# The down weights' ternary steps moved from pass two to the last pass of an adaLN block

### Which function is being tuned?

```python
def _weight_quant(w):
    scale = 1.0 / jnp.clip(jnp.mean(jnp.abs(w)), 1e-05)
    return jnp.clip(jnp.round(w * scale), -1.0, 1.0) / scale
def _act_quant(x):
    scale = 127.0 / jnp.clip(jnp.max(jnp.abs(x), axis=-1, keepdims=True), 1e-05)
    return jnp.clip(jnp.round(x * scale), -128.0, 127.0) / scale
def _bitlinear(x, w):
    return jnp.einsum('bsi,oi->bso', _act_quant(x), _weight_quant(w))
def _L0_ffn_ref(x, w_gate, w_up, w_down):        # 4096x1024, 4096x1024, 1024x4096
    gate = jax.nn.silu(_bitlinear(x, w_gate))
    return _bitlinear(gate * _bitlinear(x, w_up), w_down)
...
x = x + ga * _L0_attn_ref(h, ...)                # attention, then fc -> gelu -> proj
h = _layernorm(x, axis=-1) * (1 + cb) + sb
x = x + gb * _L0_ffn_ref(h, w_gate, w_up, w_down)
```

### What was edited?

The 64 ternary steps of the down weights leave pass two and its `prep` buffers. In pairs 1 to 9 of the gate and up pass the original float32 blocks are loaded into three new buffers (`prd`), ScalarE multiplies and rounds them in place (`d_round`), DVE clamps them into `dq` (`d_clamp`), GpSimd makes the differences as before, and `dq` and `dt`, now two buffers each, are stored from there. In pass two the sums get chunks 0 to 7 with the modulation rows in chunks 2 and 4, and chunks 8 to 14 have only gate and up blocks, four of each in turn. The broadcast load of the gate row (`gbt`) moves from the start of the gate and up pass to its last pair. DVE's row statistics of the next tiles (`y_stats`) move behind the second `e_sum` of a pair.

```diff
 
     bg = [[] for _ in range(NP)]
     stats = [("stat", w, b) for w in range(3) for b in range(64)]
-    ud = [("tern", w, b) for w in (1, 2) for b in range(64)]
+    ut = [("tern", 1, b) for b in range(64)]
     gq = [("tern", 0, 8 * (r + 4 * (y // 2)) + cc + 4 * (y % 2))
           for r in range(4) for cc in range(4) for y in range(4)]
-    NFIRST = 74
-    tern = ud[:NFIRST]
-    rest = ud[NFIRST:]
+    tern = []
     for m in range(16):
-        tern += gq[4 * m:4 * m + 4]
-        tern += rest[len(rest) * m // 16:len(rest) * (m + 1) // 16]
+        tern += gq[4 * m:4 * m + 4] + ut[4 * m:4 * m + 4]
     CT = NP - 2
-    CS = (CT + 1) * 6 // 16
-    MODC = [CS + 1, CS + 3]
+    CS = (CT + 1) // 2
+    MODC = [2, 4]
     for m in range(2):
         bg[MODC[m]].extend([("mod", m + 1, kc * 2 + hf) for kc in range(8) for hf in range(2)])
 
...
             bg[c].extend(steps[done:upto])
             done = upto
 
-    share(stats, list(range(CS + 1)), [5] + [10] * CS)
+    share(stats, list(range(CS + 1)), [5] + [5 if c in MODC else 10 for c in range(1, CS + 1)])
     tch = list(range(CS + 1, CT + 1))
-    share(tern, tch, [6 if c in MODC else 10 for c in tch])
+    share(tern, tch, [5] + [10] * (len(tch) - 1))
     bgflat = [st for c in range(NP) for st in bg[c]]
     bgbase = [0]
     for c in range(NP):
...
 
         lo, hi = bgbase[c], bgbase[c + 1]
         n = hi - lo
-        if c == 0:
+        if c in (0, CS + 1):
             cut = [0, 0, 0]
         elif c in MODC:
             cut = [0, 4, 16]
...
         cut += [cut[2] + rest // 4, cut[2] + rest // 2, cut[2] + 3 * rest // 4, n]
         return [range(lo + cut[i], lo + cut[i + 1]) for i in range(6)]
 
-    DM0 = 2
+    DM0 = 1
     NG = 2 * NT
     LN0 = 2 * NX + 2 * NP
     VA0 = 4 * NX + 2 * NP
-    TT0 = 64 * 16
     PQ = {(0, 0): 1, (0, 2): 2, (0, 1): 3, (1, 0): 4, (1, 2): 5, (0, 3): 6, (1, 1): 7, (1, 3): 8}
+
+    NPRD = [16 * len([q for q in range(len(bgflat)) if q % 3 == b]) for b in range(3)]
+    NST = [16 * stored[sl] for sl in range(4)]
+    DSRC = dr["dT"].rearrange("(q w e) m -> q e w m", w=128, e=2)
 
     def w_after(i, x):
         return 7 * NG + 7 * i + ORDER7.index(x) + 1
...
                         m, y = g_group(b)
                         if y != 1:
                             to = scr_g7[m % 4, :, (GB11, None, GB21, GB22)[y], m // 4, :]
-                    elif w == 1:
+                    else:
                         to = scr_u8[b % 8, :, b // 8, :]
-                    else:
-                        to = scr_dq[:, b // 2 % 16, 2 * (b // 32) + b % 2, :]
                     if to is not None:
                         s.dma_start(out=to, in_=pf8[sl][:]).then_inc(w8_st[sl], 16)
 
...
                     for sl in range(8):
                         s.wait_ge(w8_st[sl], 16 * stored[sl])
                     s.wait_ge(tt_st, 64 * 16)
-                    for t, r in ((sbt, 0), (cb1, 1), (gbt, 2)):
+                    for t, r in ((sbt, 0), (cb1, 1)):
                         s.dma_start(out=t[:], in_=scr_mod[r:r + 1, :].partition_broadcast(128)
                                     ).then_inc(fb_in, 16)
                     s.wait_ge(fc_mm, 32 * (NP - 1) + 16)
...
                 s.wait_ge(f_pT, 4 * tile + 2 * half + 2)
                 s.dma_start(out=scr_p[tile, half], in_=pT[half][:]).then_inc(pt_st[half], 16)
 
-            def dq_load(m):
-                if m > 0:
-                    s.wait_ge(t_sum, 64 + 4 * m)
-                s.dma_start(out=dq[:], in_=scr_dq[:, m]).then_inc(dq_in, 16)
+            def prd_load(n):
+                m, y = n // 4, n % 4
+                r = m + 16 * (y // 2)
+                if n >= 3:
+                    s.wait_ge(d_used, n - 2)
+                s.dma_start(out=prd[n % 3][:], in_=DSRC[r // 2, r % 2, :, 512 * (y % 2):512 * (y % 2) + 512]
+                            ).then_inc(prep_in[n % 3], 16)
+
+            def dq_store(m):
+                s.wait_ge(d_used, 4 * m + 4)
+                s.dma_start(out=scr_dq[:, m], in_=dq[m % 2][:]).then_inc(w8_st[m % 2], 16)
 
             def dt_store(m):
                 s.wait_ge(t_sum, 64 + 4 * m + 4)
-                s.dma_start(out=scr_dt[:, m], in_=dt[:]).then_inc(tt_st, 16)
+                s.dma_start(out=scr_dt[:, m], in_=dt[m % 2][:]).then_inc(w8_st[2 + m % 2], 16)
 
             def d_load(g, group):
                 if g == 0:
-                    s.wait_ge(tt_st, TT0 + 16 * 16)
+                    for b in range(4):
+                        s.wait_ge(w8_st[b], NST[b] + 16 * 8)
                 s.wait_ge(g_p, 7 * (group + 1))
                 for dst, src in (((DB11, scr_dq[:, :, 0, :]),),
                                  ((DT2, scr_dt[:, :, 1, :]), (DB21, scr_dq[:, :, 2, :])),
...
                 last = i == NT // 2 - 1
                 more = 2 * i + 4 < NT
                 sums = DM0 <= i < DM0 + 8
+                after = DM0 < i <= DM0 + 8
                 m = 2 * (i - DM0)
                 if last:
                     for j in range(4):
                         x1_again(j)
+                    s.dma_start(out=gbt[:], in_=scr_mod[2:3, :].partition_broadcast(128)
+                                ).then_inc(fb_in, 16)
+                if after:
+                    prd_load(4 * m - 1)
+                    dt_store(m - 2)
                 if sums:
-                    dq_load(m)
+                    prd_load(4 * m)
+                if after:
+                    dq_store(m - 1)
+                if sums:
+                    prd_load(4 * m + 1)
+                    prd_load(4 * m + 2)
                 if last:
                     a_load(0, 0)
                     a_load(0, 1)
...
                 if i > 0:
                     pt_store(2 * i - 2, 0)
                 if sums:
-                    dt_store(m)
-                    dq_load(m + 1)
+                    prd_load(4 * m + 3)
+                    prd_load(4 * m + 4)
                 if i > 0:
                     pt_store(2 * i - 2, 1)
                 if last:
...
                     pt_store(2 * i - 1, 0)
                 if more:
                     x1_load(2 * i + 4)
+                if sums:
+                    prd_load(4 * m + 5)
+                    prd_load(4 * m + 6)
+                    dq_store(m)
                 if last:
                     d_load(2, 4 * i + 2)
                 if i > 0:
                     pt_store(2 * i - 1, 1)
                 if more:
                     x1_load(2 * i + 5)
-                if sums:
-                    dt_store(m + 1)
+                if after:
+                    dt_store(m - 1)
                 if last:
                     d_load(3, 4 * i + 3)
             for x in range(4):
...
                 g.tensor_tensor(out=gF[:], in0=gF[:], in1=gH[:], op=ALU.add).then_inc(f_po, 1)
 
             def d_sums(m):
-                g.wait_ge(dq_in, 16 * (m + 1))
-                if m > 0:
-                    g.wait_ge(tt_st, TT0 + 16 * m)
-                b11, b12, b21, b22 = (dq[:, y, :] for y in range(4))
-                t1, t2, t3, t4 = (dt[:, x, :] for x in range(4))
+                g.wait_ge(d_used, 4 * m + 4)
+                g.wait_ge(w8_st[2 + m % 2], NST[2 + m % 2] + 16 * (m // 2))
+                b11, b12, b21, b22 = (dq[m % 2][:, y, :] for y in range(4))
+                t1, t2, t3, t4 = (dt[m % 2][:, x, :] for x in range(4))
                 g.tensor_tensor(out=t1, in0=b12, in1=b11, op=ALU.subtract, saturate=False
                                 ).then_inc(t_sum, 1)
                 g.tensor_tensor(out=t3, in0=b22, in1=b12, op=ALU.subtract, saturate=False
...
                     k = 4 * i + j
                     u4_sum(k)
                     c22_sum(k)
-                    if DM0 <= i < DM0 + 8 and j in (0, 3):
-                        d_sums(2 * (i - DM0) + j // 3)
+                    if j == 3 and DM0 < i <= DM0 + 8:
+                        d_sums(2 * (i - DM0) - 1)
+                    if j == 3 and DM0 <= i < DM0 + 8:
+                        d_sums(2 * (i - DM0))
                     if i + 1 < NT // 2:
                         if j == 1:
                             y_rstd(2 * i + 2)
...
                     v.tensor_reduce(out=ptot[:], in_=psums[:, :].rearrange("p (w b) -> p w b", w=3),
                                     axis=AX, op=ALU.add).then_inc(sum_step, 1)
 
+            def d_clamp(n):
+                m, y = n // 4, n % 4
+                v.wait_ge(d_act, n + 1)
+                if y == 0:
+                    v.wait_ge(w8_st[m % 2], NST[m % 2] + 16 * (m // 2))
+                    if m >= 2:
+                        v.wait_ge(t_sum, 64 + 4 * (m - 2) + 4)
+                v.tensor_scalar(out=dq[m % 2][:, y, :], in0=prd[n % 3][:, :].bitcast(I32), scalar1=1.0,
+                                scalar2=-1.0, op0=ALU.min, op1=ALU.max, saturate=False
+                                ).then_inc(d_used, 1)
+
             def e_sum(k):
                 v.wait_ge(g_p, 7 * k + 2)
```

(65 more changed lines are left out.)

### What did one profiled run look like?

How to read it: one execution, slowest core, us unless ns; L and a number is a source line. 1 busy time by engine, 2 the same in 40 slices (tenths; PEclk the granted TensorE clock), 3 DMA queues, 4 the chain that set the end, 5 groups by cost and what they waited for, 6 DMA issues and landing times.

```text
span 2942.9 us, 54937 instructions; the slowest of 8 cores (2921.8 to 2942.9 us)
## 1 busy us (share of the span) xinstructions
PE 2808.9 (95%) x17234; PEld 1595.2 (54%) x17234; DVE 2015.8 (68%) x3463; ACT 1294.1 (44%) x2221; POOL 515.2 (18%) x548
## 2 busy tenths in 40 slices
PE   5799999899899889999999999999999999999999
PEld 2456666556566657667666544444444444444444
DVE  3588888864566556666777477777777777656555
ACT  1566666453332323323332356776667767500000
POOL 1011111110000000000000144554554343100000
PEclk8899999999999999999999999999999999999999
DMA  9777777587766667666666712122221111755553
GB/s 224 142 175 181 183 182 176 138 165 202 236 195 197 182 183 213 204 190 206 194 189 192 247 49 89 63 80 89 72 80 62 51 71 67 227 189 172 172 172 115
DMA packets 373989, 457.34 MB, mean 155 GB/s; under 512 B 188612, under 2 KB 241988, under 8 KB 371912
## 3 DMA queue, kind: packets, MB, share of 16 engines
q1 hardware_dynamic: 363720, 428.66, 48.5%
q0 software_dynamic: 9984, 25.17, 5.3%
HBM read 341.52 MB, written 124.80 MB: 158 GB/s over the span
## 4 chain that ended last, share of the span: by engine, by line
PE 62%; DMA 16%; DVE 9%; issue 6%; ACT 3%; SPq 3%; DVEq 0%; POOL 0%; ACTq 0%; POOLq 0%
PE P L1336 15%; PE P L1278 13%; PE P L1348 13%; PE P L1133 5%; DMA prep<-gT 4%; PE P L1202 4%; PE P L1103 3%; PE P L1085 3%; DMA prep<-dT 3%; DMA prep<-uT 2%; PE P L1144 2%; PE P L1045 2%; DMA x2r<-scr_x 1%; DVE psums L1775 1%; DVE prep L1780 1%
## 5 line engine op out<-in xcount | busy, mean ns | idle before, releaser
L1202 PE MATMUL P<-PJ,hid 128*128 128x512 bf16 x2048 | 452.4, 380 | 1.3 <-ACT hid L2310 1.3
L2310 ACT ACTIVATE hid<-P,fcb_s 128x256 bf16<-128x256 f32 x512 | 214.9, 471 | 482.4 <-PE P L1103 482.4
L1348 PE MATMUL P<-D,Ap 128*128 128x512 fp8e4 x1792 | 388.7, 380 | 0.1
L1202 PEld LDWEIGHTS P<-PJ,hid 128*128 128x128 bf16 x2048 | 200.0, 98 | 236.5 <-issue 7.3
L1348 PEld LDWEIGHTS P<-D,Ap 128*128 128x128 f16 x1792 | 175.4, 98 | 211.9 <-issue 2.0
L850 POOL TENSOR_TENSOR va<-mv,epsc 128x1 f32<-128x1 f32 x96 | 29.5, 307 | 1411.9 <-DVE mv L1487 921.3
L1103 PE MATMUL P<-xn2T,FCa 128*128 128x256 bf16 x2048 | 240.9, 281 | 33.9 <-DVE x2r L1809 33.3
L1103 PEld LDWEIGHTS P<-xn2T,FCa 128*128 128x128 bf16 x2048 | 205.7, 101 | 70.4 <-issue 37.7
L1278 PE MATMUL P<-G,S 128*128 128x512 fp8e4 x1024 | 241.9, 379 | 0.5 <-DVE S L1892 0.5
L1336 PE MATMUL P<-Uw,XA 128*128 128x512 fp8e4 x1024 | 233.9, 379 | 0.0
L1336 PE MATMUL P<-Uw,XB 128*128 128x512 fp8e4 x1024 | 231.5, 379 | 0.0
(11 more groups left out here) (171 smaller groups left out, 4647.3 us busy)
## 6 DMA issues: line engine op xcount, KB each, us to landing
prep<-gT SPq DMA_DIRECT2D x128, 256.0 KB, 3.7
prep<-uT SPq DMA_DIRECT2D x128, 256.0 KB, 3.6
prep<-dT SPq DMA_DIRECT2D x128, 256.0 KB, 3.9
x1r<-scr_x SPq DMA_DIRECT2D x64, 512.0 KB, 4.2
scr_p<-pT SPq DMA_DIRECT2D x64, 512.0 KB, 2.9
Ap<-scr_p SPq DMA_DIRECT2D x64, 512.0 KB, 5.0
xr<-x SPq DMA_DIRECT2D x32, 512.0 KB, 5.3
scr_x<-hb SPq DMA_DIRECT2D x32, 512.0 KB, 3.9
```

The costliest lines, as they stand in the source:

```text
L1202: mm = t.matmul(out=bank[:], lhsT=hid[:, (kc + 16) % 32, 128 * j:128 * (j + 1)], rhs=PJ[:, kc, 512 * n:512 * (n + 1)], start=(kc == first) ...
L1348: mm = t.matmul(out=bank[:], lhsT=lhs[:, m, :], rhs=rhs[:, m, :], start=(first and m == 0), stop=(m == 15), skip_group_check=not first)
L2310: a.activation(out=hid[:, (oc + 16) % 32, :], in_=bank[:, CX * b:CX * b + CX], func=AF.Gelu, bias=fcb[:, oc:oc + 1]).then_inc(gelu_out, 1)
```

### How long did it take before?

| | |
|---|---|
| time, median of three runs | 2955.29 us |
| the profiled execution | 2944.42 us |
| its span, slowest core (core 6) | 2942.9 us, cores 2921.8 to 2942.9 |
| granted TensorE clock, mean of each core | 0.982 to 0.986 |
| busy, share of the span | PE 95%, DVE 68%, ACT 44%, POOL 18% |
| 1000 to 1050 us (sums) | PE 42.31 of 50 us, DVE 30.18, clock 0.93, DMA 62% |
| 1250 to 1300 us (ternary steps) | PE 50.00 of 50 us, DVE 33.56, clock 1.00, DMA 69% |
| 2000 to 2260 us (gate and up) | PE 259.50 of 260 us, DVE 198.73, ACT 179.53, POOL 136.38, DMA 22% |
| ScalarE copy of 128 x 512 float32 (line 2357) | 596 ns |

### What happened to the run time?

Run time went down by 0.78%.

The kernel takes 2928.93 us against 2953.84 us for the kernel before (medians of four runs each): ratio 0.9922, 95% interval 0.9899 to 0.9944, so 0.8% faster. One of the four runs after took 3081.46 us, with the cores of one die at a granted clock of 0.92 to 0.93, and the ratio leaves it out. The profiled execution after took 2929.81 us. That of before, 2944.42 us, was quicker than any other run of its kernel on record, so the two profiles differ by 14.6 us and the medians by 24.9 us.

A forecast was written before the change was run, and what follows sets the result against it. In pass two's sums chunks TensorE was taken to wait for banks that DVE, queued behind late weight blocks, frees late. Pass two's gain, the last pass's start and its price: 2955 - 30 - 2 + 4 = 2927 us, range 2908 to 2946.

The forecast's parts named there:

- the gain: Pass two: fewer background steps per sums chunk bring chunks from 62.5 us back to about 57; 30 us gained.
- the price: Last pass (gate, up, product): added roundings on ScalarE and clamps on DVE, eight each a pair, cost 4 us.
- two more sums chunks and jitter to keep about 20: Pass two: about 20 us of the excess over TensorE's own time was expected to remain, leaving 30 us gained.
- 50 us excess: Pass two: all 14 chunks together were taken to stand about 50 us above TensorE's own time.
- The start of the gate and up pass: Start of the last pass: the gate row's broadcast leaves it, where TensorE waits 2.7 us for xq; 1 to 2 us gained.
- 0.5 us for each of eight pairs, 4 us: Last pass: allowance for two clamps ahead of the sum that the seventh gate product needs, with some 0.6 us to spare.
- The scenario against it: Last pass: clamps wait on ScalarE, TensorE stalls 4 us a pair, pass two gains only 20; about 2967 us; slower 0.08.

### Why was the prediction right, and where its terms were not?

The time, 2927 us forecast and 2928.93 measured, came out so close by luck: the gain was forecast some 20 us too small and the price 31 us too small. In the two profiles the errors leave 11 us; the medians agree better, as the profiled run before was 9.4 us quicker than its kernel's median.

**Where the gain comes from: right in kind, too small.** The forecast was that chunks in which the weights are summed are slow because DVE stands in line for late weight blocks and frees TensorE's banks late, and that about 30 steps a chunk instead of 35 bring them back to TensorE's own time. They came back: chunks of 56.6 us instead of 60.2, waits for those banks down from 33.3 to 8.5 us. The failed term is "two more sums chunks and jitter to keep about 20" of the 50 us excess: almost none of it stayed. Pass two gained 51.0 us on core 6 (50.3 in the mean of the eight cores), not 30. About a third of that is not waiting but the clock, which the forecast didn't name: with TensorE waiting less, its mean granted clock among the sums rose from 0.96 to 0.99 (1.00 is 2.4 GHz, the upper of its two levels), and its busy time for the same products fell by 16.6 us.

**Both halves were needed.** With the down steps taken out but the sums still in six chunks, pass two gained 19.1 us and the kernel took 2966.79 us, slower than before. With the wider spread alone, and the down steps still in pass two, the ternary chunks took 70.5 us and the kernel 2987.41 us. In the mean of the eight cores pass two takes 952.6 us before, 936.9 with the removal alone, 986.2 with the spread alone and 902.3 with both. The main cause of the measured gain is that no chunk of pass two is overfull any more: with 30 sums instead of 35 in a full chunk, and 20 ternary steps behind them, chunks take 56.6 us, next to TensorE's own 56.5.

**The start of the gate and up pass: as forecast, but not tested alone.** With the load of the gate row, broadcast to all partitions, gone from it, TensorE's wait for the first quantised tile fell from 2.7 to 1.1 us on core 6, where 1 to 2 us were forecast. Over the cores it was 1.1 to 5.6 us before and at most 1.1 after. This is part of the 51.0 us.

**What the gate and up pass pays: wrong by a factor of nine.** The down blocks' ternary steps now run here: ScalarE rounds a block and DVE clamps it to -1..1. "0.5 us for each of eight pairs, 4 us" was taken from DVE's durations as if they held anywhere; the pass grew by 34.7 us, and TensorE waits 30.2 us in it at three places where it had waited 1.0. Of these, 12.5 us come from one pair of clamps that stands beside GpSimd's modulation of the next tile: 3.77 us instead of 0.75. With those clamps one block earlier, and all work kept, no clamp took over 0.422 us, the 12.5 us were gone, the pass fell to 875.9 us and the kernel's median to 2916.0 us (one of its four runs took 2939.12). Another 9.7 us come from DVE's sums of the next pair's quantised tiles (the S sums), with both inputs in SBUF, that now meet GpSimd's second group of differences (up to 1.19 us instead of 0.43); with that group elsewhere they took 0.43 us again, though the clamps then stood longer and the kernel gained nothing (2930.25 us). The last 8.0 us, in all 15 pairs that have a next tile, are on the sum behind DVE's row statistics, which the change moved. With the clamps and the differences moved so, the statistics put back and all the work kept, waits on that sum fell to 0.8 us, the pass took 866.7 us and the kernel 2907.38 us. So two thirds of the price, 22.9 of 34.7 us, is the order and not the work. Of the last 11.8 us, 8.2 are waits behind clamps that stand beside the moved differences and the modulation; the rest wasn't taken apart.

The Trainium skill, page "SBUF — State Buffer", section "Who interferes with whom", says that DVE's tensor_scalar in its two-port modes contends with GpSimd for a pair of ports that one instruction holds to its end, that a tensor_tensor with two inputs in SBUF contends with a GpSimd instruction that reads SBUF, and that tensor_reduce never contends on this chip. By that rule the S sums had to stand still, the clamps too if they run in such a mode, and the maxima beside them not; the trace agrees: clamps 2.57 us and S sums 1.19 us at the longest, and a maximum at 2053.70 us that took its usual 0.69 us with GpSimd at work since 2052.95.

**The scenario against it did half happen.** The strongest way to a slower kernel was put as stalls of 4 us a pair in eight pairs. The pass grew by 34.7 us, 4.3 for each of eight. Its mechanism, clamps that wait for ScalarE, was not the one: at the place read ScalarE had finished 3.7 us before the clamps began, and no clamp has idle time of DVE ahead of it. It didn't decide the sign because pass two gained 51 us and not the 20 that went with it.

### What carries over to other kernels?

Background work on an in-order engine can be nearly free in one stage and dear in the next: here chunks with 30 sums or 20 ternary steps took 56.6 us, those with 35 sums 63.5 to 64.0 and those with 30 ternary steps 70.5. So look at the fullest stage and test both the removal and the respreading: here each alone loses, and together they gain. When work moves to DVE in a stage where GpSimd is busy, read GpSimd's timeline first and take an instruction's duration only from a place where GpSimd is as busy; a long maximum beside an unchanged median in the trace is the sign of such a meeting. A stage's length by one tensor's first and last instruction showed 2 us changes that the kernel's time couldn't.

### What was not expected of the hardware?

The meeting is charged to DVE as busy time, not as a wait: DVE's clamps were shown busy for 3.77 us while they stood. It goes the other way as well: GpSimd's sum of 512 elements a partition, 1.27 us as a rule, took 1.43 to 1.45 us eight times in the gate and up pass, each time begun while a pair of clamps ran (at 2030.88 us, for one, with the clamps from 2030.43). Before the change none took over 1.277 us. And clearing one meeting made room for another effect: with GpSimd's odd group of differences moved, waits of about 2 us came once a pair, and the granted clock fell to 0.83 in the slice from 1880 to 1890 us, behind 10 us in which TensorE was busy for 8.71. Four products in a row there took 631 ns each instead of 379, at the lower of the clock's two levels, 1.2 GHz. Why there is open: slices in which TensorE was busy for only 7.98 and 7.97 us were followed by slices at 1.00.
